# Reordering transposes and low parts in the first attention and at the border to the second

## What was changed

In the first attention, each unit now issues the scores of the next unit, then two runs of transposes (chunk 0 and chunk 1, or chunk 0 and the query of the next head), then two thirds of the product, and then what is left of the transposes and of the product. ScalarE and VectorE follow this order: VectorE takes both maxima first and then the low part of chunk 0, and the normalisation of a finished head comes behind that. At the border, VectorE's normalisation of the tile before is moved three instructions later, the low parts of two queries come ahead of the last normalisation, the transposes of the second half of the rows and their copies come ahead of the first batch's last query projection, and GpSimd's memset of `vcol` waits for the last normalisation.

```diff
     for u in range(U):
+        order.append(("p", CH * u))
         if u % 2 == 0 and u // 2 + 1 < GRP:
             order.append(("q", u // 2 + 1))
-        order += [("p", CH * u + j) for j in range(CH)]
+        order += [("p", CH * u + j) for j in range(1, CH)]
...
 # ScalarE, attend
+                    hi_p(g, CH * u)
                     if u % 2 == 0 and u // 2 + 1 < GRP:
                         hi_q(g, u // 2 + 1)
-                    hi_p(g, CH * u)
...
 # VectorE, attend
                     if u % 2 == 1:
                         reciprocals(g, u // 2)
-                    if u == 0:
-                        lo_q(g, 1)
                     if u + 1 < U:
                         maximum(g, 2 * u + 2)
+                        if u:
+                            maximum(g, 2 * u + 3)
+                    lo_p(g, CH * u)
+                    if u % 2 == 0 and u // 2 + 1 < GRP:
+                        lo_q(g, u // 2 + 1)
                     if u == 0:
-                        lo(g, ("p", 0), ptL[:, 0, :], ptH[:, 0, :])
-                    if u and u % 2 == 0 and u // 2 + 1 < GRP:
-                        lo_q(g, u // 2 + 1)
+                        maximum(g, 3)
                     if u % 2 == 1 and u >= 3:
                         normalise_o(g, (u - 3) // 2)
-                    if u + 1 < U:
-                        maximum(g, 2 * u + 3)
-                    for c in range(max(CH * u, 1), CH * u + CH):
-                        lo(g, ("p", c), ptL[:, c % NPT, :], ptH[:, c % NPT, :])
+                    for j in range(1, CH):
+                        lo_p(g, CH * u + j)
...
 # TensorE, attend
                 for u in range(U):
-                    if u % 2 == 0 and u // 2 + 1 < GRP:
-                        transpose_q(g, u // 2 + 1)
+                    turn_query = u % 2 == 0 and u // 2 + 1 < GRP
                     if u == 0:
                         scores(g, 1, (0,))
-                        transpose_probs(g, 0, 0)
+                    elif u + 1 < U:
+                        scores(g, u + 1)
+                    else:
+                        times_v(g, u - 1, 0)
+                    transpose_probs(g, u, 0)
+                    if turn_query:
+                        transpose_q(g, u // 2 + 1)
+                    else:
+                        transpose_probs(g, u, 1)
+                    if u == 0:
                         scores(g, 1, (1,))
                     elif u + 1 < U:
-                        scores(g, u + 1)
-                    for j in range(CH):
-                        if u == U - 1:
-                            times_v(g, u - 1, j)
-                        if u or j:
-                            transpose_probs(g, u, j)
-                        if 0 < u < U - 1:
-                            times_v(g, u - 1, j)
+                        times_v(g, u - 1, 0)
+                        times_v(g, u - 1, 1)
+                    else:
+                        times_v(g, u - 1, 1)
+                        times_v(g, u - 1, 2)
+                    if turn_query:
+                        transpose_probs(g, u, 1)
+                    transpose_probs(g, u, 2)
+                    if 0 < u < U - 1:
+                        times_v(g, u - 1, 2)
...
 # the border, VectorE
-            if t:
-                normalise_1(t - 1)
             dve.wait_ge(y_done, t + 1)
             tile_stats(y[:, t, :], stats2[:, t, :], mv2[:, t, :], stats2_done, 2 * t)
             dve.wait_ge(stats2_done, 2 * t + 2)
             dve.scalar_tensor_tensor(y[:, t, :], y[:, t, :], mv2[:, t, 0:1], gamma[:],
                                      ALU.subtract, ALU.mult).then_inc(affine_step, 1)
+            if t:
+                normalise_1(t - 1)
...
+        for m in range(2):
+            query_low(dve, 0, m)
         normalise_1(RT - 1)
-        for n in range(B * NQ - 1):
+        for n in range(2, B * NQ - 1):
             query_low(dve, n // NQ, n % NQ)
...
 # the border, ScalarE (rows copied by copy_rows)
+        copy_rows(0)
+        for b in range(B):
             for m in range(NQ):
+                if b == 0 and m == NQ - 1:
+                    copy_rows(1)
...
 # the border, TensorE (transposes in turn_rows)
+        turn_rows(0)
+        pe.wait_ge(S.wq1_in, 16)
+        for b in range(B):
             pe.wait_ge(xnT1_done, 2 * b + 2)
             for m in range(NQ - b):
+                if b == 0 and m == NQ - 1:
+                    turn_rows(1)
...
 # the second attention, GpSimd
     def gpsimd(pool):
+        pool.wait_ge(S.xn1_done, RT)
         pool.memset(vcol[:], 0.0).then_inc(zeroed, 1)
```

More of the change, by code:

```diff
@@ L509, in normalise_o, with lo_p @@
                                   ALU.mult).then_inc(o_normed, 1)
+            def lo_p(g, c):
+                lo(g, ("p", c), ptL[:, c % NPT, :], ptH[:, c % NPT, :])
             def attend(g):
@@ L857, in ffn0 @@
     xn1_done, tr1_done, xnT1_done = sem("xn1_done"), sem("tr1_done"), sem("xnT1_done")
+    S.xn1_done = xn1_done
     pe_q, q_hi, q_lo = sem("a_pe_q"), sem("a_q_hi"), S.q_lo
@@ L1074, in scalar, with copy_rows @@
             act.activation(y[:, t, :], bank[t][:], ACT.Copy).then_inc(y_copied, 1)
-        for b in range(B):
+        def copy_rows(b):
             for t in (2 * b, 2 * b + 1):
@@ L1170, in tensor, with turn_rows @@
             i.then_inc(pe_fc2, 1)
-        for b in range(B):
+        def turn_rows(b):
             for t in (2 * b, 2 * b + 1):
@@ L1178, in tensor @@
                 i.then_inc(tr1_done, 1)
-            pe.wait_ge(S.wq1_in, 16)
+        turn_rows(0)
+        pe.wait_ge(S.wq1_in, 16)
+        for b in range(B):
             pe.wait_ge(xnT1_done, 2 * b + 2)
             for m in range(NQ - b):
+                if b == 0 and m == NQ - 1:
+                    turn_rows(1)
                 pe.wait_ge(*free_q[b][m])
```

## The program it belongs to

```python
x = x + tanh(g_xattn[0]) * L0_xattn(layernorm(x), ctx)   # the first attention
x = x + tanh(g_ffn[0])   * L0_ffn(layernorm(x))          # y = layernorm(shared + routed)
x = x + tanh(g_xattn[1]) * L1_xattn(layernorm(x), ctx)   # the second attention, head size 16
x = x + tanh(g_ffn[1])   * L1_ffn(layernorm(x))          # quantised, gated

# inside L0_xattn
scores = einsum("bhgqd,bhkd->bhgqk", q, k) / sqrt(128)
probs = softmax(scores, axis=-1)
out = einsum("bhgqk,bhkd->bhgqd", probs, v)
# inside L1_xattn
q = layernorm(x) @ Wq
```

## Where the time went without the edit

| what | value |
|---|---|
| time, median of 3 runs | 980.94 us (979.95 to 981.2) |
| time of the profiled execution | 978.86 us |
| its span | 976.9 us |
| TensorE matmuls busy | 943.8 us (97%) |
| VectorE busy | 636.6 us (65%) |
| ScalarE busy | 479.5 us (49%) |
| GpSimd busy | 353.2 us (36%) |
| granted clock of TensorE | 0.997 |

### One profiled run, no edit

How to read it: one execution, slowest core, us unless ns; L and a number is a source line. 1 busy time by engine, 2 the same in 40 slices (tenths; PEclk the granted TensorE clock), 3 DMA queues, 4 the chain that set the end, 5 groups by cost and what they waited for, 6 DMA issues and landing times. The chain is left out here.

```text
span 976.9 us, 18799 instructions
## 1 busy us (share of the span) xinstructions
PE 943.8 (97%) x7004; PEld 826.3 (85%) x7004; DVE 636.6 (65%) x1107; ACT 479.5 (49%) x937; POOL 353.2 (36%) x256
## 2 busy tenths in 40 slices
PE   6999999999999999999999999999999998999996
PEld 4889989898998899899989989998987886777755
DVE  6776567556755764675567557656754665888856
ACT  4465336535633653464356336544624602666644
POOL 1363324423631733344245316244214721062042
PEclk9999999999999999999999999999999999999998
DMA  6021103202110320032021202200006213854001
GB/s 236 2 86 28 41 1 86 64 0 72 25 54 0 86 61 3 0 93 58 0 75 22 54 0 86 84 2 9 25 15 224 86 44 113 199 116 58 2 1 44
DMA packets 40694, 55.03 MB, mean 56 GB/s; under 512 B 8656, under 2 KB 20560, under 8 KB 40656
## 3 DMA queue, kind: packets, MB, share of 16 engines
q1 hardware_dynamic: 40080, 54.49, 20.3%
q10 hardware_dynamic: 576, 0.00, 0.0%
HBM read 50.22 MB, written 4.26 MB: 56 GB/s over the span
## 5 line engine op out<-in xcount | busy, mean ns | idle before, releaser
L480 DVE TENSOR_TENSOR ptL<-tbank,ptH 128x512 fp32r<-128x512 f32 x192 | 132.2, 689 | 69.6 <-ACT ptH L322 67.0
L322 ACT ACTIVATE ptH<-tbank 128x512 fp32r<-128x512 f32 x192 | 115.8, 603 | 111.4 <-PE tbank L618 111.1
L618 PE MATMUL tbank<-ident,probs 128*128 128x128 f32 x860 | 131.5, 275 | 3.0 <-DVE ptL L480 2.7
L493 DVE TENSOR_REDUCE negmax<-score 128x1 f32<-128x768 f32 x128 | 120.4, 950 | 9.6 <-PE score L80 9.2
L343 ACT ACTIVATE probs<-score,negmax 128x768 f32<-128x768 f32 x128 | 115.7, 904 | 15.1 <-DVE negmax L493 14.9
L78 PE MATMUL obank<-ptH,vH 128*128 128x256 f32 x384 | 121.4, 316 | 0.0
L230 POOL TENSOR_TENSOR rnorm<-sumsq,neg_half 128x2 f32<-128x2 f32 (+1 forms) x80 | 71.6, 898 | 120.9 <-DVE sumsq L453 120.9
L451 DVE TENSOR_REDUCE sumsq<-probs 128x2 f32<-128x256 f32 (+1 forms) x80 | 42.0, 525 | 106.3 <-ACT probs L317 65.6
L80 PE MATMUL obank<-ptH,vL 128*128 128x256 f32 x384 | 108.7, 283 | 0.0
L618 PEld LDWEIGHTS tbank<-ident,probs 128*128 128x128 f32 x860 | 96.9, 140 | 13.5 <-DVE ptL L480 9.6
L79 PE MATMUL obank<-ptL,vH 128*128 128x256 f32 x384 | 108.2, 282 | 0.0
(11 more groups left out here) (282 smaller groups left out, 2254.9 us busy)
## 6 DMA issues: line engine op xcount, KB each, us to landing
wqo_stage<-in_wq SPq DMA_DIRECT2D x9, 1024.0 KB, 5.7
wqo_stage<-in_wo SPq DMA_DIRECT2D x8, 1024.0 KB, 7.1
factors<-r_scratch SPq DMA_DIRECT2D x32, 256.0 KB, 4.0
wkv_stage<-in_wkv SPq DMA_DIRECT2D x9, 512.0 KB, 6.5
a_qS<-q_scratch SPq DMA_DIRECT2D x24, 128.0 KB, 5.4
ctx_stage<-in_ctxT SPq DMA_DIRECT2D x2, 1024.0 KB, 7.1
kS<-k_scratch SPq DMA_DIRECT2D x32, 64.0 KB, 2.8
q_scratch<-qpart SPq DMA_DIRECT2D x16, 128.0 KB, 1.9
```

The source lines that it names most:

```text
L322: act.activation(out, tbank[c % 2][:], ACT.Copy, scale=scale).then_inc(t_hi, 1)
L480: i = dve.tensor_tensor(out, tbank[c % 2][:], f32(hi), ALU.subtract)
L493: dve.tensor_reduce(negmax[:, m:m + 1], score[m % 2][:, 0:SKV], AX.X, ALU.max, negate=True).then_inc(s_max, 1)
L618: i = pe.transpose(tbank[c % 2][:, n * P:(n + 1) * P], block_in, S.ident[:])
```

## Forecast, written ahead of the run

The prediction took TensorE to bound both places. From 980.9 us it added 5.6 given back and took off 5.3 for waits, 1.8 for the border and 0.5 for caution: 978.9 us, range 975.0 to 982.0.

## Timing with the edit

The kernel needs nearly the same time, 0.48% less.

| what | value |
|---|---|
| time, median of 9 runs | 974.54 us (973.77 to 978.86) |
| the kernel before, 9 runs beside them | 980.62 us (978.89 to 984.62) |
| ratio | 0.9952, interval 0.9937 to 0.9966 |
| time and span of the profiled execution | 978.86 us, 976.9 us |
| TensorE, VectorE, ScalarE, GpSimd busy | 948.0, 634.4, 478.8, 353.1 us |

The medians are 6.1 us apart; the ratio makes it 4.7 us (3.3 to 6.2), or 976.2 us on the 980.94 us stated at the top. Either way the kernel is faster by clearly more than 0.2%.

What follows compares the result with a forecast made beforehand.

Steps and rivals of the forecast that it cites:

- the attention at about zero: First attention: 5.3 us of waits removed against 5.6 us of new waits, so the attention comes out at about zero.
- The waits taken away: First attention: 16 waits of the probability transposes for VectorE's low parts go, 0.33 us each, 5.3 us saved.
- Transposes run together save nothing by themselves: First attention: running two chunks of transposes together issues the same instructions, so by itself it saves nothing.
- What would be given back: First attention: new waits from the added pressure of the new order, 0.7 us in each of eight turns, 5.6 us.
- 0.2 us for each of two units with a query: First attention: the query stands between the first two chunks and the third needs its bank; 0.2 us per unit.
- 0.3 us in unit 0: First unit of each turn: its second maximum comes later and its exponential already holds up the scores; 0.3 us lost.
- The strongest way to the other side: Query's low part holds the third chunk 0.5 us in three units a turn: 12 us lost, 985.8 us; slower given 0.11.
- The border (1.8 us): Before the second attention: its scores start 1.5 to 2 us earlier through fuller engines and earlier query stores; counted 1.8 us.
- The half microsecond put on top for caution: Whole sum: a further 0.5 us taken off because the attention's estimate was held to be on the cautious side.

## Afterwards

### Why the prediction was nearly right in the sum and wrong about the attention

I forecast 978.9 us, 2.0 us faster than before, with the attention at about zero and the border at 1.8 us. Measured: 974.54 us, 6.1 us faster by the medians and 4.7 us by the ratio. The median lies 0.5 us under the range of 975.0 to 982.0; the ratio applied to the stated 980.94 us gives 976.2 us, inside it. The direction was right and the size too small, by the attention, which I had at about zero and which gave about 4 us.

**The main cause.** The first attention takes eight turns, one for each key head, of eight units, 0 to 7, and each unit turns its probabilities in three chunks through two banks. VectorE normalised a finished head (1.09 us) ahead of the low part that frees such a bank (each chunk is split into a high part, copied by ScalarE, and a low part, taken by VectorE, which reads the bank last), and TensorE waited for the bank 0.33 us in units 3 and 5 of each turn. With only that instruction moved behind the low part and all else as before, the turns went from 88.85 us to 88.31 us, 4.3 us in all. The medians went from 980.5 to 973.9 us, but about 2 us of that is the clock: in the runs with a mean granted clock of 0.999 or more it was 978.0 to 973.2 us. With the change in place and only that instruction put back, turns were 90.02 us and the time 988.0 us. The second cause is the border between the feed-forward block and the second attention: changed alone, it gave 978.0 us, ratio 0.9976.

**The waits taken away (5.3 us): right, and a little small.** I read 0.33 us from the distance of the starts and not 0.17 us from the idle time. All 16 waits vanished, and with them 0.75 us a turn, 6.0 us in all. Counted from the start of a unit's scores to the start of the next unit's (or of the query's transposes, where they came first), unit 3 went from 5.95 to 5.56 us and unit 5 from 5.93 to 5.57.

**Transposes run together save nothing by themselves: right in the sum.** VectorE's order and the border without TensorE's new order measured 973.95 us, no different from the whole change, with turns of 88.32 against 88.34 us. Inside the turn two things cancel. With VectorE's instruction moved alone, unit 3 fell only to 5.74 us, since the next query's transposes then waited for a bank; with the new order it fell to 5.56 us. The new order pays that back in units 7 and 0.

**What would be given back (0.7 us a turn, 5.6 us in all): wrong, and this is the step that failed.** Outside units 3 and 5 the turn became 0.24 us longer, 1.9 us in all. The term had two parts, and it missed a third.
- 0.2 us for each of two units with a query, whose low part I thought would hold the third chunk. Those units are as long as before, 6.00 and 6.01 us against 6.03 and 6.04. The timeline of the changed kernel shows the low part of the query ending at 244.76, and the third chunk starting as the second half of the row at 244.46, which runs 0.43 us a chunk: at 244.89, with 0.13 us to spare by this reckoning. My chain of ScalarE and VectorE work was estimated some 0.3 us too long, and a wait that exists only if the chain is longer than the slack must not be booked from an estimate that rough.

```profile
242.59 0.60 PE L621 MATMUL tbank<-ident,q_rows 128*128 128x128 f32 x4
...
244.02 0.74 DVE L483 SCALAR_TENSOR_TENSOR qTL<-tbank,wqk,qTH 128x512 fp32r<-128x512 f32 x1
...
244.46 1.04 PE L621 MATMUL tbank<-ident,probs 128*128 128x128 f32 x8
```

- 0.3 us in unit 0, for a later second maximum. The distance from the start of unit 0 (with the query's transposes before, with its scores now) to the scores of the next unit went from 4.06 to 4.14 us only. With unit 0 put back into its old order the turns took 88.21 us instead of 88.34, so the term exists, at 0.13 us a turn.
- Nothing was booked for unit 7, and most of what was given back is there, 0.20 us a turn: chunks 0 and 1 run together with no scores ahead of them, and chunk 1 is held up by the low part of the last chunk of unit 6. The wait that I looked for in the query units exists, in a unit that has no query.

**The strongest way to the other side (the query's low part holds the third chunk by 0.5 us in each unit with a query, 985.8 us): did not happen as told,** but the danger was real in another place. TensorE's new order takes about half a microsecond of VectorE's lead. With the normalisation in its old place the waits for the bank rose from 0.33 to 0.8 us, and the kernel took 7.5 us more than before although it kept the border's gain.

**The border (1.8 us): right.** It measured 2.06 us between the row transposes and the first scores, and 2.1 us in the kernel that has it alone (15.25 us). The low parts of two queries fill VectorE's wait for GpSimd, the queries are on their way to DRAM and back sooner (their load is issued 9.3 us behind the row transposes instead of 11.8, and the wait of 1.28 us for it is gone), and the projections run on. The normalisation took 0.55 us instead of 1.14 us, now that the memset comes behind it and not beside it. That agrees with the Trainium skill, "SBUF — State Buffer", section "Who interferes with whom": a `tensor_scalar` of VectorE can run in a mode that needs the port pair it shares with GpSimd, and whoever issues first makes the other wait; in the trace of before the memset of 0.95 us started at 812.96 and the normalisation at 813.05. The order agrees; of the size the trace shows less than a full stop, as the normalisation ended at 814.19, 0.28 us behind the memset, and the same instruction without a memset beside it takes 0.54 us (spans of GpSimd are rough). How much each of the border's four edits gives was not tried one by one.

**The half microsecond put on top for caution** had no row behind it and should not have been a term.

### What to carry to other kernels

On an engine that frees another's buffers, put the instruction that frees one ahead of work that nobody waits for yet: one such move shortened the turns as much as the reordering of three engines did. But look at who needs the bank behind it, too: half of one wait only moved to the next user of a bank. Read a wait from the distance between starts, since the idle time of a pipelined TensorE showed half of it. Before a term for a new wait goes into a sum, set the chain's length beside the slack from rows, and where their difference is within the error of the estimate, give it a chance and not a price. And compare two kernels with runs at the same clock: here a median of five runs looked about 2 us too good by the clock.

### What the runs showed of the hardware

The granted clock of TensorE can fall within a kernel that keeps it 97% busy. At about 48 to 51 us TensorE has waits of 1.8 us and 1.1 to 1.5 us close together, ahead of the first turn's scores. In the profiles of the kernel before and of the border's part alone it stayed at 2.4 GHz there, in the other six it fell to 1.2 GHz behind or within them, for 3.4 us in five and 6.8 us in one. These are the first scores in the kernel before, and in the one with VectorE's instruction moved alone:

```profile
50.73 0.49 PE L78 MATMUL score<-kTH,qTH 128*128 128x512 f32 x1 [1.06 <-DVE kTL L480]
```

```profile
51.19 0.79 PE L78 MATMUL score<-kTH,qTH 128*128 128x512 f32 x1 [1.06 <-DVE kTL L480]
```

And the latter in stretches (busy time and instructions of TensorE's matmuls and weight loads, VectorE, ScalarE and GpSimd, then granted clock, DMA share, GB/s):

```profile
51.00:52.00 1.00, 0.81 (x2) 0.72 (x3) 0.23 (x2) 0.79 (x3) 0.00 (x0) 0.50 0.03 8
52.00:54.00 2.00, 2.00 (x10) 1.81 (x9) 1.06 (x2) 0.00 (x0) 0.35 (x1) 0.50 0.00 0
54.00:55.00 1.00, 1.00 (x6) 0.87 (x5) 0.47 (x2) 0.64 (x2) 1.00 (x1) 0.85 0.00 0
```

The fall of 3.4 us costs about 1.4 us. From these first scores to the next group's first projection it took 42.76 us in the kernel before (50.73 to 93.49) and 43.62 us here (51.19 to 94.81), though a turn is 0.54 us shorter. Another microsecond was lost ahead of the scores: 38.87 us from the launch's first projection in the kernel before, 39.90 us here. The first eight projections had a middle duration of 0.60 us there and 0.72 us here, where the shortest take 0.39 to 0.40 us. That points to a slower start, and is shown by no more than two profiles. A fall can come elsewhere too: the changed kernel's profile had one of 10.2 us from 825.8, and took 157.3 us from the second attention's first scores to the end, where the kernel that has VectorE's new order and the border's change, and TensorE's old order, took 153.6 us.

This goes with the spread of single runs of one kernel: of the 32 runs of the kernel before in the experiments, the seven at a mean clock of 0.999 took 977.0 to 978.3 us, and the four at 0.991 took 983.7 to 985.2 us.

The mean clock was 0.999 or more in 14 of 59 runs of the kernels that have unit 0 in its old order (the kernel before, the border alone, VectorE's order alone and with the border, and the change with unit 0 put back), and in none of 24 runs of those with unit 0 in the new order, where the query's transposes no longer break up the wait. That points to the new order making the fall more frequent, and is no proof: no run isolated it, and the mean also counts falls at other places (the profile of the kernel before has 0.997 by a fall in its last 6 us alone). The Trainium skill, "TensorE: Matmul & The Clock Gate", section "What's actually happening", has the throttled state as the default that activity releases, and says that the timing runs freely and isn't reset when a kernel starts, so that the moment differs from run to run; that fits the same kernel showing both.
